# Six of sixteen units per pair by DMA transpose in layer 4 instead of four, clips on VectorE, and the output product of layers 3 and 4 in two pieces

## The diff under test

- In layer 4's odd groups the units with `u % 4 == 2` (head 6) also go by GpSimd and DMA: 8 more units of the 64. They get slots of their own for the weights, the bounds and the f16 parts (the last two sets of parts alternate), and GpSimd splits the values of head 6 too.
- `weigh_parts` makes the three f16 products for each head that came by DMA.
- Four of the eight clips of layer 4's adjacency tiles move from GpSimd to VectorE, at steps 23, 26, 39 and 43; two logarithms move three steps later.
- The output product of layers 3 and 4 is made one query tile at a time: at steps 16p+29 and 16p+32 instead of both at 16p+28 (both at step 76 for the last pair). VectorE adds each tile to x by itself.

The core of the diff:

```diff
@@ -52,7 +52,7 @@
 LAST_STEP = 8 * (GROUPS - 1) + 22
 RECIPS_AT = [8 * group + 12 for group in range(GROUPS)]
 NORMALISED_AT = [at + (5 if group == GROUPS - 2 else 7) for group, at in enumerate(RECIPS_AT)]
-WEIGHTED_AT = [16 * pair + 28 for pair in range(PAIRS)]
+WEIGHTED_AT = [(16 * pair + 29, 16 * pair + 32) for pair in range(PAIRS - 1)] + [(16 * PAIRS + 12, 16 * PAIRS + 12)]
 
 
 
@@ -98,7 +98,8 @@
 
 def by_dma(a, u):
 
-    return u % 4 == 0 and (a != 1 or u // 8 % 2 == 1)
+    odd = u // 8 % 2 == 1
+    return (u % 4 == 0 and (a != 1 or odd)) or (a == 2 and odd and u % 4 == 2)
 
 
 DMA_UNITS = [(a, u) for a in range(3) for u in range(UNITS) if by_dma(a, u)]
@@ -107,7 +108,19 @@
 
 def dma_home(u):
 
-    return u // 4 % 2, u // 8 % 2
+    return u // 2 % 4, u // 8 % 2
+
+
+def slot_of(a, u):
+
+    if not by_dma(a, u):
+        return u % 4
+    return {0: 0, 4: 4, 2: 5, 6: 6}[u % 8]
+
+
+def before_in_slot(a, u):
+
+    return max((v for v in range(u) if slot_of(a, v) == slot_of(a, u)), default=None)
 
 
 def dma_count(a, u):
@@ -116,12 +129,18 @@
 
 
 LOGS_AT = [{11: 0, 15: 1, 22: 2, 30: 3, 38: 4, 46: 5}, {4: 0, 9: 1, 23: 2, 30: 3, 38: 4, 46: 5},
-           {6: 0, 14: 1, 22: 2, 30: 3, 38: 4, 46: 5}]
+           {6: 0, 14: 1, 25: 2, 30: 3, 41: 4, 46: 5}]
+CLIPS_AT = {23: 4, 26: 5, 39: 6, 43: 7}
 
 
 def turned_owner(a, u):
 
     return "act" if a and u % 16 == 9 else "dve"
+
+
+def weighted(s):
+
+    return [(pair, n) for pair in range(PAIRS) for n in range(2) if WEIGHTED_AT[pair][n] == s]
 
 
 def turn_ring():
@@ -140,8 +159,8 @@
                 ring.add((a, "O", (s - 20) // 8), "dve")
             if a and s in RECIPS_AT:
                 ring.add((a, "R", RECIPS_AT.index(s)), "act")
-            if a and s in WEIGHTED_AT:
-                ring.add((a, "W", WEIGHTED_AT.index(s)), "dve")
+            for pair, n in weighted(s) if a else ():
+                ring.add((a, "W", pair, n), "dve")
 
     attention(0)
     for t in range(NT):
@@ -321,11 +340,14 @@
     stats = small[:, 160:208].rearrange("p (t s) -> p t s", t=NT)
     mean_var = small[:, 208:224].rearrange("p (t s) -> p t s", t=NT)
     var_eps, rstd = small[:, 224:232], small[:, 232:240]
-    low_units = sb("low_units", [P, 8])
+    low_units = sb("low_units", [P, 12])
     v_parts = sb("v_parts", [P, 2, NT, 2, HD], F16)
     late_bytes = staged[:, 1:3, :].rearrange("p i n -> p (i n)")
     split_p = [home.bitcast(F16).rearrange("p (s n) -> p s n", s=2)
-               for home in (w_o_both[:, :, :, :].rearrange("p a c n -> p (a c n)"), late_bytes, late_bytes)]
+               for home in (w_o_both[:, :, :, :].rearrange("p a c n -> p (a c n)"), late_bytes)]
+    split_last = w_down[:, :, :, :].rearrange("p s f n -> p (s f n)").rearrange("p (b s n) -> p b s n", b=2, s=2)
+    last_slots = w_up[:, :, :, :].rearrange("p s c n -> p (s c n)").bitcast(F32).rearrange("p (i n) -> p i n", i=2)
+    v_sixth = qkv_bytes[:, 0:NT * HD].bitcast(F16).rearrange("p (s m x) -> p s m x", s=2, m=NT)
     pt_parts = flat.bitcast(F16).rearrange("p (b u s m q) -> p b u s m q", b=2, u=8, s=2, m=NT)
 
 
@@ -382,23 +404,34 @@
 
     def probs_slot(a, u):
 
-        if u % 8 == 4:
+        slot = slot_of(a, u)
+        if slot < PROBS:
+            return probs[:, slot, :]
+        if slot == PROBS:
             return qkv_bytes[:, 0:N] if a == 0 else spare[:, :]
-        return probs[:, u % PROBS, :]
-
-    def low_slot(u):
-
-        at = u % PROBS if u % 8 != 4 else PROBS
+        return last_slots[:, slot - PROBS - 1, :]
+
+    def low_slot(a, u):
+
+        return low_units[:, slot_of(a, u):slot_of(a, u) + 1]
+
+    def lift_slot(u):
+
+        at = 8 + u // 2 % 4
         return low_units[:, at:at + 1]
 
-    def lift_slot(u):
-
-        at = PROBS + 1 + u // 4 % 2
-        return low_units[:, at:at + 1]
-
-    def before_in_slot(u):
-
-        return u - (8 if u % 4 == 0 else 4)
+    def staged_parts(a, u):
+
+        if a < 2:
+            return [split_p[a][:, part] for part in range(2)]
+        nth = DMA_NTH[a, u] - DMA_NTH[2, 0]
+        return [split_last[:, nth % 2, part] for part in range(2)]
+
+    def v_of_head(h):
+
+        if h == 6:
+            return v_sixth
+        return v_parts[:, :, :, h // HG, :]
 
     def first_turned(a, u):
 
@@ -776,13 +810,16 @@
 
             def split_unit(a, u):
 
-                nth, whole, (hi, lo) = DMA_NTH[a, u], probs_slot(a, u), (split_p[a][:, part] for part in range(2))
-                before = [v for b, v in DMA_UNITS[:nth - 1] if b == a][-1:]
+                nth, whole, (hi, lo) = DMA_NTH[a, u], probs_slot(a, u), staged_parts(a, u)
+
+                earlier = [v for b, v in DMA_UNITS[:nth - 1] if b == a]
+                before = earlier[-2:-1] if a == 2 else earlier[-1:]
                 pool.wait_ge(a_exp, exps_before[a] + u + 1)
+                if earlier:
+                    pool.wait_ge(p_split, nth - 1)
                 for v in before:
                     n, b = dma_home(v)
                     pool.wait_ge(turned_in[0][n][b], dma_count(a, v))
-                    pool.wait_ge(p_split, nth - 1)
                 pool.tensor_scalar(hi, whole, 1.0, 0.0, ALU.mult, ALU.add).then_inc(p_hi, 1)
                 for v in before:
                     n, b = dma_home(v)
@@ -797,6 +834,11 @@
                 pool.tensor_scalar(v_parts[:, 0], heads, 1.0, 0.0, ALU.mult, ALU.add).then_inc(p_v, 1)
                 pool.wait_ge(p_v, 2 * a + 1)
                 pool.tensor_tensor(v_parts[:, 1], heads, v_parts[:, 0], ALU.subtract).then_inc(p_v, 1)
+                if a == 2:
+                    sixth = v_sb[:, :, 6 * HD:7 * HD]
+                    pool.tensor_scalar(v_sixth[:, 0], sixth, 1.0, 0.0, ALU.mult, ALU.add).then_inc(p_v, 1)
+                    pool.wait_ge(p_v, 2 * a + 3)
+                    pool.tensor_tensor(v_sixth[:, 1], sixth, v_sixth[:, 0], ALU.subtract).then_inc(p_v, 1)
 
             def reciprocal_std(nth, start, end):
 
@@ -887,12 +929,11 @@
 
                 pool.wait_ge(pe_dense, dense.filled((3, "xT", 2 * (pair // 2) + 1)))
                 add_row(pair, R_BO[2])
-            for n in range(2 * GROUPS):
-                split_unit(2, 4 * n)
-                if n == 0:
+            for u in range(0, UNITS, 2):
+                if by_dma(2, u):
+                    split_unit(2, u)
+                if u == 0:
                     split_v(2)
-                if n in (4, 5, 8, 9):
-                    clip(3 * NT + 4 + (4, 5, 8, 9).index(n))
             reciprocal_std(5, 0, 4)
             reciprocal_std(6, 4, 6)
             reciprocal_std(7, 6, NT)
@@ -927,12 +968,17 @@
                                             src[:, (4 * i + q) * P:(4 * i + q + 1) * P], ident[:, :])
                     last.then_inc(pe_turn, 1)
 
-            def weigh_parts(group, m, term):
+            def weigh_parts(a, group, m, term):
 
                 v_part, p_part = TERMS[term]
-                return pe.matmul(bank_o[0:HD, :], v_parts[:, v_part, m, group % 2, :],
-                                 pt_parts[:, group % 2, :, p_part, m, :].rearrange("p (n j) q -> p n j q", n=2)[:, :, 0, :],
-                                 start=(m == 0 and term == 0), stop=(m == NT - 1 and term == 2), skip_group_check=True)
+                for j in range(HG):
+                    if by_dma(a, 8 * group + j):
+                        last = pe.matmul(bank_o[32 * j:32 * j + 32, :], v_of_head(HG * (group % 2) + j)[:, v_part, m, :],
+                                         pt_parts[:, group % 2, :, p_part, m, :].rearrange("p (n j) q -> p n j q", n=2
+                                                                                           )[:, :, j, :],
+                                         start=(m == 0 and term == 0), stop=(m == NT - 1 and term == 2),
+                                         skip_group_check=True)
+                return last
 
             def attention(a, meanwhile):
                 pe_v(pe, a, 0)
@@ -956,27 +1002,31 @@
                             for owner in ("act", "dve"):
                                 pe.wait_ge(turn_free[owner], turned_by(a, group, owner))
                             if by_dma(a, 8 * group):
-                                for v in (8 * group, 8 * group + 4):
+                                for v in range(8 * group, 8 * group + 8):
+                                    if not by_dma(a, v):
+                                        continue
                                     n, b = dma_home(v)
                                     for part in range(2):
                                         pe.wait_ge(turned_in[part][n][b], dma_count(a, v))
                             if group == 0:
-                                pe.wait_ge(p_v, 2 * a + 2)
+                                pe.wait_ge(p_v, 8 if a == 2 else 2 * a + 2)
                             if a * GROUPS + group >= 1:
                                 pe.wait_ge(a_o, a * GROUPS + group)
                         g = group % 2
```

(91 more changed lines are left out.)

## The program it belongs to

```python
# layer 1 (L0): no output product
scores = einsum('bihd,bjhd->bhij', Q, K) / sqrt(hd) + soul_bias + log(adj + 1e-9)
x = x + einsum('bhij,bjhd->bihd', softmax(scores), V)
# layer 3 (L2)
weights = softmax(q @ k.T / sqrt(Hd) + (2*adj - 1)) * (0.25 + 0.75*adj)
weights = weights / maximum(weights.sum(-1), 1e-6)
hidden = hidden + (weights @ v) @ Wo + bo          # then layernorm, feed-forward
# layer 4 (L3)
logits = q @ k.T / sqrt(DK) + log(clip(adj, 1e-8, None))
out = (softmax(logits) @ v) @ Wo.T + bo
x = layernorm(x + out) * gamma + beta
```

## The kernel as it stood

| what | value |
|---|---|
| times of 3 runs | 567.79, 610.77, 734.95 us |
| profiled execution, own time | 568.15 us |
| its span (slowest core; all: 559.4 to 566.3) | 566.3 us |
| TensorE matmul busy | 515.9 us (91%) |
| VectorE busy | 468.8 us (83%) |
| ScalarE busy | 426.0 us (75%) |
| GpSimd busy | 318.1 us (56%) |
| chain that ended last, by engine | TensorE 50%, VectorE 18%, GpSimd 9%, ScalarE 8%, DMA 6% |
| mean granted TensorE clock, slowest core | 0.985 |
| weighted sums, whole kernel | f32 101.3 us in 1216 matmuls, f16 65.5 us in 480 |

### One profiled run, no edit

The page is one execution under the profiler, slowest core; times in us unless marked ns, Lnnn a source line. Parts: engine busy times, 40 slices in busy tenths (PEclk is TensorE's granted clock), DMA queues, the critical chain, the costliest instruction groups (busy, mean ns, idle before and its releaser), DMA issues.

```text
span 566.3 us, 11675 instructions; the slowest of 8 cores (559.4 to 566.3 us)
## 1 busy us (share of the span) xinstructions
PE 515.9 (91%) x4378; PEld 348.9 (62%) x4378; DVE 468.8 (83%) x901; ACT 426.0 (75%) x733; POOL 318.1 (56%) x223
## 2 busy tenths in 40 slices
PE   6988989998998898989999999889998799999994
PEld 4454656565677685656667666645866566666662
DVE  4699979989759997798989999585248889899977
ACT  4479979997725546699999998585437999999970
POOL 1057879698964404988585814657033457574431
PEclk9999989999998999999999999999999899999998
DMA  8999786657613332966050424500039785644441
GB/s 226 215 186 167 147 121 112 153 98 179 118 56 139 114 110 51 125 101 135 2 113 38 76 77 56 142 10 2 1 56 141 120 152 89 134 75 65 77 68 74
DMA packets 102679, 58.31 MB, mean 103 GB/s; under 512 B 86624, under 2 KB 93536, under 8 KB 102496
## 3 DMA queue, kind: packets, MB, share of 16 engines
q1 hardware_dynamic: 102624, 57.58, 51.3%
HBM read 26.10 MB, written 1.05 MB: 48 GB/s over the span
## 4 chain that ended last, share of the span: by engine, by line
PE 50%; DVE 18%; POOL 9%; ACT 8%; DMA 6%; issue 6%; SPq 2%; POOLq 0%; DVEq 0%; ACTq 0%
PE bank_tr L926 15%; PE bank_sc L502 10%; PE bank_o L973 7%; PE bank_sc L917 7%; DVE probs L1346 6%; PE bank_o L933 4%; ACT probs L1220 3%; POOL w_o_both L791 3%; PE bank_sc L1103 2%; DVE pt L602 2%; DVE pt L1403 2%; PE bank_tr L1012 2%; POOL ring_adj L474 2%; DMA q_cat<-pt 2%; DMA pt<-in_x_cols 1%
## 5 line engine op out<-in xcount | busy, mean ns | idle before, releaser
L1220 ACT ACTIVATE probs<-probs,low_units 128x1024 f32<-128x1024 f32 x168 | 192.4, 1145 | 18.6 <-DVE low_units L1346 13.5
L1346 DVE CUSTOM_DVE_ANT_0 probs<-bank_sc,ring_adj 128x1024 f32<-128x1024 f32 x168 | 203.2, 1216 | 3.4 <-PE bank_sc L917 3.2
L926 PE MATMUL bank_tr<-ident,probs 128*128 128x128 f32 x1248 | 171.9, 279 | 15.2 <-ACT pt L1184 5.5
L926 PEld LDWEIGHTS bank_tr<-ident,probs 128*128 128x128 f32 x1248 | 142.0, 142 | 60.8 <-issue 21.0
L1403 DVE COPY pt<-bank_tr 128x512 f32<-128x512 f32 x152 | 104.5, 688 | 23.6 <-PE bank_tr L926 21.3
L917 PE MATMUL bank_sc<-k_cat,q_cat 96*128 96x512 f16 x384 | 112.6, 382 | 12.0 <-DVE low_units L1346 6.6
L1184 ACT ACTIVATE pt<-bank_tr 128x512 f32<-128x512 f32 x168 | 97.3, 586 | 18.6 <-PE bank_tr L926 17.7
L973 PE MATMUL bank_o<-pt,v_sb 128*32 128x256 f32 x1216 | 101.3, 387 | 0.0
L933 PE MATMUL bank_o<-pt,v_parts 128*32 128x256 f16 x480 | 65.5, 276 | 4.4 <-ACT pt L1184 1.7
L933 PEld LDWEIGHTS bank_o<-pt,v_parts 128*32 128x32 f16 x480 | 41.0, 96 | 35.3 <-issue 29.1
L917 PEld LDWEIGHTS bank_sc<-k_cat,q_cat 96*128 96x128 f16 x384 | 34.1, 98 | 32.3 <-DVE low_units L1346 12.0
(11 more groups left out here) (131 smaller groups left out, 831.2 us busy)
## 6 DMA issues: line engine op xcount, KB each, us to landing
ring_adj<-in_adj SPq DMA_DIRECT2D x32, 512.0 KB, 5.3
q_cat<-pt SPq DMA_DIRECT2D x36, 128.0 KB, 5.0
staged<-in_w_late SPq DMA_DIRECT2D x15, 256.0 KB, 4.2
k_cat<-pt SPq DMA_DIRECT2D x18, 128.0 KB, 3.7
k_cat<-pt SPq DMA_DIRECT2D x9, 256.0 KB, 7.1
x_sb<-in_x_rows SPq DMA_DIRECT2D x1, 1024.0 KB, 12.1
rows<-in_rows SPq DMA_DIRECT2D x1, 896.0 KB, 7.0
pt<-in_w_first SPq DMA_DIRECT2D x3, 256.0 KB, 5.9
```

Source lines behind the costliest of these rows:

```text
L926: last = pe.transpose(bank_tr[:, turn.bank((*key, i)), q * P:(q + 1) * P], src[:, (4 * i + q) * P:(4 * i + q + 1) * P], ident[:, :])
L1220: act.activation(probs_slot(a, s), probs_slot(a, s), ACT.Exp, scale=-1.0, bias=lift_slot(s) if by_dma(a, s) else low_slot(s), accum_out=su ...
L1346: dve.tensor_tensor_reduce(probs_slot(a, u), bank_sc[:, 2 * (u % 2):2 * (u % 2) + 2, :], ring_adj[:, tile % 4, :], -1.0, BIG, ALU.add, ALU ...
```

## Forecast, written ahead of the run

TensorE was taken to set layer 4's pace, VectorE and ScalarE having about 5% to spare. 4.4 us gained, less 1.5 at the end, plus 0.3 from products, gave about 3 off 568: 565 us, range 560 to 572.

## Timing with the edit

The kernel needs nearly the same time, 0.33% more.

The changed kernel takes 569.46 us (median of 20 runs) against 568.25 us (20 runs of the kernel before): a ratio of 1.0033, 95% interval 1.002 to 1.0046. It is slower by 0.33%, 1.9 us, where 3 us less were forecast. (Of the three times told of before, 610.77 and 734.95 us are of disturbed runs, which the ratio leaves out.)

What follows compares the result with a forecast made beforehand.

Steps and rivals of the forecast that it cites:

- the forecast's sum: Whole kernel: 4.4 us gained, 1.5 given back, 0.3 won by the split products; about 3 us off 568.
- what a pair gains where nothing collides: Layer 4: TensorE gives up 2.1 of 29.7 us per pair; outer pairs shorten about 1.7, middle ones 0.5.
- The weighted sums cost no more with two heads in f16 parts: Layer 4's weighted sums: slightly more instructions, same time expected, at worst 0.5 us back per pair.
- the forecast's 4.4 gained: Layer 4's four pairs together: outer ones about 1.7 us each, middle ones 0.5, where VectorE becomes the limit.
- the 1.5 it gave back for the late transpose at the end: End of layer 4: unit 62's DMA transpose arrives near 554 us, so the last group waits about 1.5 us.
- the output products do the same work in two pieces: 0 to 1 us won: Output products, layer 3 too: splitting leaves the work the same and wins 0 to 1 us.
- a clip costs VectorE its own length and no more: Layer 4's middle pairs: two clips each, 0.7 to 1.4 us a clip; with lifts, more than the removed copies gave.
- The other side: Strongest way to a slower kernel: eight transfers meet in 14 us in odd groups, sums wait, clips delay reductions; 574 us.
- The way to 574 us: Layer 4's odd groups: the weighted sum waits for the fourth unit by 2 us in each of four groups.
- the clips hold up the score reductions: Layer 4, part of the case for 574 us: clips delay the score reductions; no separate size given.

## Looking back

### Why the forecast was wrong

The forecast was 565 us, 3 us less; the kernel became 1.9 us slower (ratio 1.0033, interval 1.002 to 1.0046). The time lies inside the range of 560 to 572 us, but moved the other way.

**Main cause.** Taking two more units per pair off TensorE gained about what was forecast (2.9 us), and three losses of the same change that the forecast's sum did not have (4.8 us) outweighed it: TensorE finds the PSUM bank of the split output product still taken (1.2 us in layer 3), a clip on VectorE runs into a GpSimd instruction (2.0 us), and the last weighted sums run in part at half clock behind a wait (1.6 us). With the three undone together (the last group of layer 4 transposed on TensorE as before, the second clip two steps earlier, layer 3's output product whole at its old step) and the rest of the change kept, the kernel took 0.9957 of the time before (0.9939 to 0.9975), 2.4 us less than before.

A step is one unit's turn on every engine (the score of unit s, the transposes of unit s-3), about 1.85 us. The marks between which intervals are taken are the starts of two short matmuls that stand at the same steps in every kernel here; the times are means of the eight cores.

**Right: what a pair gains where nothing collides.** The forecast took 1.7 us for a pair without clips and 0.5 for one in which VectorE becomes the limit. Steps 44 to 60 of layer 4, without a clip, fell from 29.71 to 28.06 us on every core. Steps 28 to 44, with two, fell to 29.02 where no low clock was carried in, and steps 12 to 28 from 28.51 to 28.04 with the clip moved. The weighted sums cost no more with two heads in f16 parts (TensorE busy 6.04 of 6.6 us in the last group) than with one (6.05). From step 60 to the start of the last sums 0.1 us was gained. That is 2.9 us in all, which is also the forecast's 4.4 gained less the 1.5 it gave back for the late transpose at the end. In the last pair two wrong sizes cancel by luck: TensorE gained 2.3 us there and not 1.7, and waited 2.2 us more and not 1.5.

**Wrong, the step that failed first: "the output products do the same work in two pieces: 0 to 1 us won".** The work was the same, the PSUM bank was not. At the new step the first piece takes the bank that ScalarE empties last, behind an exponential; TensorE stands still 0.39 us and two intervals of layer 3 grow from 16.41 to 16.99 us each, 1.16 us together, equal on all cores. With nothing changed but the product, the kernel took 1.0035 of the time before (1.0016 to 1.0053). In the changed kernel the second piece gives 1.1 us back at the end of layer 4, where it fills part of a wait, so that making the product whole again there and in layer 3 changed nothing (1.0039). The split alone, and the rest of the change without it, each cost what both cost together.

**Wrong, a cost left out: the clock at the end.** The step was that unit 62's transpose comes late and the last group waits about 1.5 us. The wait came, and it was free: TensorE ends its transposes 2.3 us sooner, waits 3.0 us instead of 0.8, and starts the last sums 12.02 us after the mark of step 60 instead of 12.11. What the step left out is what comes behind: the clock was granted at 0.50, and the last sums took 8.2 us instead of 6.7, so the last matmul ends 1.5 us later than before (20.29 against 18.82). The two parts are shown apart: with unused matmuls in the wait the clock stayed at 1.00 and the sums took 6.6 us; on the three cores of another run where the clock stayed high after the same wait, the last matmul came at 18.72. With the last group back on TensorE it came at 18.79, and the kernel fell to 0.9999 of the time before (0.9975 to 1.0024).

**Missed: the clip against GpSimd.** The step was that a clip costs VectorE its own length and no more. The clips were priced by width, 0.7 to 1.4 us each, and three of them took 0.69. The fourth took 1.67 on all cores, because it met a GpSimd instruction that had 1.1 us left to run. One microsecond on VectorE became 1.86 us of idle TensorE, and on six cores a stretch at half clock. Two steps earlier the same clip took 0.69 us, and steps 12 to 44 became 2.0 us shorter (59.07 to 57.06). The whole time fell from 1.0033 to 1.0015 of the time before (0.9993 to 1.0037), an interval that still holds 1.0033; that the clip's move helped is shown by the intervals and not by the whole time.

**The other side, as it was put.** The way to 574 us was that the weighted sums wait 2 us in each of four odd groups. They wait in two: the first (0.8 to 1.9 us) and the last. In the two between the transposes land in time. That the clips hold up the score reductions came true for one of the four.

**Left open.** The wait at the first group with four DMA heads was taken out in no run. On the slowest core ScalarE is busy all of the 13 us before it (451 to 464 us); on two cores the wait ends with a copy and not with a DMA. What it costs net was not measured, but it may bear on the time of the slowest core: in the changed kernel and in three of its five variants, the slowest core of the profiled execution is the one with the longest steps 12 to 28 (30.57 to 32.83 us), where half clock followed this wait. No run kept the product in two pieces and moved the first piece to another step, so that the bank is the cause is read from the trace (TensorE waits for ScalarE's copy), not from a run that changes the bank alone. The time with the wait filled by unused matmuls, 1.0035 (1.0016 to 1.0053), did not show the 0.9 us that its trace shows.

### What to carry to other kernels

When work is taken off the engine that sets the pace, ask what the chain beside it (exponential, split, DMA) does at the last use, where no later work hides it: there the engine only waits longer, which by itself cost nothing here, and may come back at half clock, which did. When an instruction moves to another step, look up which buffer of the ring it now gets and who empties that one, and which instruction of the neighbour engine runs at that moment. A change of several parts wants each part timed alone: here two parts cost 0.35% and 0.39% alone and 0.33% together.

### What the runs showed of the hardware

- A VectorE clip of 128x1024 f32 in SBUF takes 0.69 us, as long as the copy of half its width out of PSUM (0.69). Started 1.03 us into a GpSimd subtraction of 2.14 us it took 1.67 us and ended 0.56 us after that one. The other way round a GpSimd conversion that began 0.25 us into a clip took 1.34 instead of 1.04 us.
- A standstill of about 1.86 us was followed by a stretch at the 1.2 GHz level on six of eight cores in the changed kernel, and on two to seven of eight in three variants; one of 3.0 us on eight of eight in one kernel and on five of eight in another. So behind the same 3.0 us the sums start at full clock on one core and at half clock on the next: from the last transposes to the last matmul it took 9.75, 11.4 or, on one core, 12.7 us in the same program.
